# Inverse lengths and labels for two pairs in one transfer

**Profiler page.** How to read it: one execution, slowest core, us unless ns; L and a number is a source line. 1 busy time by engine, 2 the same in 40 slices (tenths; PEclk the granted TensorE clock), 3 DMA queues, 4 the chain that set the end, 5 groups by cost and what they waited for, 6 DMA issues and landing times.

```text
span 2733.9 us, 60001 instructions
## 1 busy us (share of the span) xinstructions
PE 2680.9 (98%) x15798; PEld 2206.8 (81%) x15798; DVE 2127.5 (78%) x5415; ACT 2115.3 (77%) x4906; POOL 1873.3 (69%) x1236
## 2 busy tenths in 40 slices
PE   6999999999999999999999999999999999999996
PEld 4888888888888888888888888888888888888885
DVE  5887787778777777777877877787777877777775
ACT  6777777777777777777777777777777777777775
POOL 4776767767676676766767667676666766667675
PEclk8999999999999999999999999999999999999998
DMA  8667676666666767676676666766667666676764
GB/s 278 196 182 190 185 192 189 189 199 190 191 190 188 197 190 193 175 195 198 187 196 181 189 184 183 192 190 191 191 177 211 190 191 191 177 208 185 193 176 127
DMA packets 246172, 520.47 MB, mean 190 GB/s; under 512 B 40872, under 2 KB 175888, under 8 KB 245753
## 3 DMA queue, kind: packets, MB, share of 16 engines
q1 hardware_dynamic: 245033, 513.33, 67.2%
q10 hardware_dynamic: 720, 2.48, 0.2%
HBM read 512.18 MB, written 3.52 MB: 189 GB/s over the span
## 4 chain that ended last, share of the span: by engine, by line
PE 97%; issue 1%; DMA 1%; DVE 0%; POOL 0%; SPq 0%; ACT 0%; POOLq 0%; DVEq 0%; ACTq 0%
PE banks L802 93%; PE banks L777 4%; DMA raw_all<-L_conv_train_feats 0%; PE banks L815 0%; DMA rkd<-rk_rows 0%; POOL tsc_all L504 0%; SPq L233 0%; DVE lo_all L642 0%; POOL prods L521 0%; POOL terms L535 0%; ACT sq_all L381 0%; DVE banks L713 0%; DVE banks L631 0%; DVE lo_all L724 0%; SPq L237 0%
## 5 line engine op out<-in xcount | busy, mean ns | idle before, releaser
L666 DVE CUSTOM_DVE_ANT_0 banks<-banks,labb 121x484 f32<-121x484 f32 x1920 | 1270.3, 668 | 552.7 <-ACT banks L400 546.6
L400 ACT ACTIVATE banks<-banks 121x484 f32<-121x484 f32 x1920 | 1077.9, 561 | 573.3 <-PE banks L802 561.6
L802 PE MATMUL banks<-hi_all,te_hi 128*121 128x484 f32 x3840 | 1472.5, 383 | 10.3 <-DVE lo_all L724 9.4
L802 PE MATMUL banks<-lo_all,te_hi 128*121 128x484 f32 x3840 | 1466.2, 382 | 0.0
L802 PE MATMUL banks<-hi_all,te_lo 128*121 128x484 f32 x3840 | 1156.3, 382 | 2.0 <-issue 1.9
L498 POOL TENSOR_TENSOR sumsq<-sq_all 128x484 f32<-128x484 f32 x484 | 597.2, 1234 | 805.9 <-DVE lo_all L642 805.5
L504 POOL TENSOR_TENSOR tsc_all<-raw_all,rkb 128x968 f32<-128x968 f32 x483 | 1103.9, 2285 | 30.9 <-DMA rkb<-rkd 29.8
L802 PEld LDWEIGHTS banks<-hi_all,te_hi 128*121 128x121 f32 x3840 | 700.3, 182 | 164.0 <-issue 22.9
L802 PEld LDWEIGHTS banks<-hi_all,te_lo 128*121 128x121 f32 x3840 | 700.0, 182 | 147.7 <-issue 4.8
L802 PEld LDWEIGHTS banks<-lo_all,te_hi 128*121 128x121 f32 x3840 | 700.0, 182 | 140.3
L642 DVE TENSOR_TENSOR lo_all<-tsc_all,hi_all 128x968 fp32r<-128x968 f32 x481 | 624.9, 1299 | 0.6 <-ACT hi_all L388 0.6
(11 more groups left out here) (68 smaller groups left out, 462.4 us busy)
## 6 DMA issues: line engine op xcount, KB each, us to landing
raw_all<-L_conv_train_feats SPq DMA_DIRECT2D x495, 484.0 KB, 7.2
rkb<-rkd SPq DMA_DIRECT2D x485, 242.0 KB, 6.9
labb<-labd SPq DMA_DIRECT2D x482, 228.8 KB
te_both<-L_conv_test_feat SPq DMA_DIRECT2D x17, 484.0 KB, 8.9
te_both<-L_conv_train_labels SPq DMA_DIRECT2D x32, 226.9 KB, 3.7
rkd<-rk_rows SPq DMA_DIRECT2D x260, 2.8 KB
te_rkb<-rkd SPq DMA_DIRECT2D x17, 242.0 KB, 5.3
one<-quotd SPq DMA_DIRECT2D x68, 58.6 KB
```

The lines of the kernel that those rows point to most:

```text
L400: act.activation(bank, bank, ACT.Exp, accum_out=column(den, par, s, t)).then_inc(exped, 1)
L666: dve.tensor_tensor_reduce(out=s_bank[(s * JT + t) % BANKS], in0=s_bank[(s * JT + t) % BANKS], in1=labb[s % LAB][:, :], scale=1.0, scalar=0.0,
L802: mm = pe.matmul(s_bank[(s * JT + t) % BANKS], te_part(te, par, c, t), part[:, c, :], start=(k == 0), stop=(k == 5))
```

**Starting point.**

| | before |
|---|---|
| time, median of 3 | 2737.48 us |
| the profiled execution: time / span | 2736.42 / 2733.9 us |
| granted TensorE clock, mean | 0.993 |
| busy share of the span: TensorE, VectorE, ScalarE, GpSimd | 98%, 78%, 77%, 69% |
| time of the DMA queue's packets, as a share of 16 engines | 67.2% |
| DMA packets: in all / under 2 KB | 246172 / 175888 |
| the chain that ended last: TensorE | 97% |

**Task.**

```python
NMEM, NSEQ, C, WF, HF = (30, 16, 256, 22, 22)          # p2 = 22 * 22 = 484
tr = tr / jnp.sqrt(jnp.einsum('bij,bij->bj', tr, tr))[:, None, :]
te = te / jnp.sqrt(jnp.einsum('bij,bij->bj', te, te))[:, None, :]
sim = jnp.einsum('bij,bik->bjk', te, tr).reshape(nseq, p2, nmem, p2).transpose(2, 0, 1, 3)
labels_down = _bilinear(train_labels, (wf, hf)).reshape(nmem, nseq, p2)
p = jax.nn.softmax(softmax_temp * sim, axis=3)
pmt_down = jnp.einsum('mnij,mnj->mni', p, labels_down).reshape(nmem, nseq, wf, hf)
pmt = _bilinear(pmt_down, (wl, hl))
mean, std = jnp.mean(pmt, axis=0), jnp.std(pmt, axis=0, ddof=1)
return jnp.exp(20 / (1 + std ** 2) - 20) * mean + test_scores
```

**Modification.** Two neighbouring rows of 484 inverse lengths, and two of labels, are spread by one transfer, with a run of 3872 bytes to each partition in place of 1936. The buffers of two pairs lie next to each other. SyncE issues both kinds at even pairs alone: inverse lengths for the pairs 6 and 7 ahead (5 ahead before), labels for the pairs 2 and 3 ahead (2 ahead before). The waits change with it: `mulled` at q + 4 (q + 2 before), `summed` through pair q - 1 (q - 2 before), the roots' way to memory at the first pair of a round (the second before). At the start the third spread also waits for pair 1's multiply.

```diff
-SPREAD = 5
+SPREAD = 6
...
-        rkb = [sb(f"rkb{s}", [P, PIX]) for s in range(RK)]
+        rkb_all = sb("rkb_all", [P, RK * PIX])
+        rkb = [rkb_all[:, s * PIX:(s + 1) * PIX] for s in range(RK)]
...
-        labb = [sb(f"labb{s}", [JP, PIX]) for s in range(LAB)]
+        labb_all = sb("labb_all", [JP, LAB * PIX])
+        labb = [labb_all[:, s * PIX:(s + 1) * PIX] for s in range(LAB)]
...
-            def spread(s, b):
-                sp.dma_start(rkb[s % RK][:, :], rkd[b % 2, s % U:s % U + 1, :].broadcast_to((P, PIX))).then_inc(rkb_in[s % RK], 16)
+            def spread(s):
+
+                two = rkd[s // U % 2:s // U % 2 + 1, s % U:s % U + 2, :].rearrange("b r k -> b (r k)")
+                sp.dma_start(rkb_all[:, s % RK * PIX:(s % RK + 2) * PIX], two.broadcast_to((P, 2 * PIX))).then_inc(rkb_in[s % RK], 16)
...
             def spread_labels(s, par):
-                sp.dma_start(labb[s % LAB][:, :],
-                             labd[par, s % NMEM:s % NMEM + 1, :].broadcast_to((JP, PIX))).then_inc(labb_in[s % LAB], 16)
+                two = labd[par:par + 1, s % NMEM:s % NMEM + 2, :].rearrange("b r k -> b (r k)")
+                sp.dma_start(labb_all[:, s % LAB * PIX:(s % LAB + 2) * PIX],
+                             two.broadcast_to((JP, 2 * PIX))).then_inc(labb_in[s % LAB], 16)
...
-            spread(0, 0)
-            spread(1, 0)
+            spread(0)
             sp.wait_ge(labd_out, 32)
-            for q in range(LABELS):
-                spread_labels(q, 0)
-            spread(2, 0)
-            spread(3, 0)
+            spread_labels(0, 0)
+            spread(2)
             sp.wait_ge(laid, 1)
-            spread(4, 0)
+            sp.wait_ge(mulled, 2)
+            spread(4)
...
-                    sp.wait_ge(mulled, q + (SPREAD - RK + 1))
-                    if u == U - SPREAD:
-                        sp.wait_ge(rk_out, (n2 * (TWO // U) + b) * 64 + 64)
-                        if i == 2:
-                            spread_test(b)
-                    spread(s + SPREAD, (s + SPREAD) // U)
-                    if (s + LABELS) % NMEM == 0:
-                        sp.wait_ge(labd_out, n * 32 + 64)
-                    sp.wait_ge(summed, q * JT + (SUMMED0 + JT * (LABELS - LAB + 1)))
-                    spread_labels(s + LABELS, (s + LABELS) // NMEM % 2)
+                    if s % 2 == 0:
+                        sp.wait_ge(mulled, q + (SPREAD - RK + 2))
+                        if u == 0:
+                            sp.wait_ge(rk_out, (n2 * (TWO // U) + b) * 64 + 64)
+                            if i == 2:
+                                spread_test(b)
+                        spread(s + SPREAD)
+                        if (s + LABELS) % NMEM == 0:
+                            sp.wait_ge(labd_out, n * 32 + 64)
+                        sp.wait_ge(summed, q * JT + (SUMMED0 + JT * (LABELS - LAB + 2)))
+                        spread_labels(s + LABELS, (s + LABELS) // NMEM % 2)
...
-                pool.wait_ge(rkb_in[s % RK], loads * 16)
+                pool.wait_ge(rkb_in[s % RK // 2 * 2], loads * 16)
...
-                        dve.wait_ge(labb_in[s % LAB], n2 * (TWO // LAB * 16) + (s // LAB * 16 + 16))
+                        dve.wait_ge(labb_in[s % LAB // 2 * 2], n2 * (TWO // LAB * 16) + (s // LAB * 16 + 16))
```

More of the change, by code:

```diff
@@ L366, in _ @@
                 sp.wait_ge(tr_in[s], (PAIRS // RAW + 1) * 16)
-            for q in range(PAIRS, PAIRS + SPREAD):
+            for q in range(PAIRS, PAIRS + SPREAD, 2):
                 sp.wait_ge(rkb_in[q % RK], (q // RK + 1) * 16)
-            for q in range(PAIRS, PAIRS + LABELS):
+            for q in range(PAIRS, PAIRS + LABELS, 2):
                 sp.wait_ge(labb_in[q % LAB], (q // LAB + 1) * 16)
```

**Predicted.** The prediction took TensorE to bound the loop, busy 499.40 of 500 us. It counted nothing in the loop and 1 us at the start: 2737.5 + 1 = 2738.5 us, with a range of 2735.5 to 2742.5.

**Effect.**

| | before | after |
|---|---|---|
| time, median of 4 | 2736.73 us (2735.87 to 2738.38) | 2762.93 us (2761.0 to 2765.82) |
| the profiled execution: time / span | 2736.42 / 2733.9 us | 2761.0 / 2758.6 us |
| time of the DMA queue's packets, as a share of 16 engines | 67.2% | 65.2% |
| DMA packets: in all / under 2 KB | 246172 / 175888 | 179504 / 48963 |

What follows compares the result with a forecast made beforehand.

Steps and rivals of the forecast that it cites:

- none of the transfers lies on TensorE's path: In the loop: the change removes only work of the DMA and SyncE queues, so it is worth nothing visible.
- the copy of pair 0's lengths: At the start: ScalarE's copy, leading to the first matmul, waits up to 1.6 us more; estimated 1 us.
- The loads behind the third spread: At the start: they wait for pair 1's multiply, starting at about 35.3 instead of 31.93; the first lands at about 42.5.
- the square that wants the first of them: At the start: wants its load at 42.27, just before it lands, but sits behind filled banks; nothing counted.
- The labels: In the loop: asked for two pairs ahead, 11 us, sometimes some 3 less; a spread lands in 6.9, so in time.
- The rival: Each six-pair round: late labels make VectorE lag, delaying TensorE 0.3 us, 2762 us; slower by over 0.2% had chance 0.09.

**Why the prediction was wrong.**

**The main cause.** The kernel became 26 us slower (2736.73 to 2762.93 us) because the transfers for the loop's last pairs now fill the DMA engines when TensorE's instructions for the jump back to the loop's head have to come through the same engines. At the first jump the DMA share in the microseconds ahead of it rose from 3% to 97%, the block of instructions came 2.1 us later in TensorE's round, at 372.8 us, and TensorE stood still from 373.7 to 375.6. At each of the seven jumps the block came 2.0 to 3.6 us later than before, and the first matmul followed it by 2.8 to 3.0 us. A jump costs 3.2 us more at the mean, the seven 22.3 us in all, and rounds without a jump are as long as before (33.07 and 33.06 us). With only the last two loads of the loop moved ahead of the spread, and so out of that stretch, the kernel took 2743.63 us and its profiled execution 2738.64 us, without the gap at that first jump and with TensorE's waits inside the loop back at 3.1 us in all (2.7 before). With 1.45 MB of useless copies put into that stretch of the kernel before, it took 2754.52 us; with the same copies half a loop earlier, 2735.83 us.

**The step that failed.** The prediction said that none of the transfers lies on TensorE's path, so that in the loop the change is worth nothing that can be seen. It looked at the transfers' data alone, and those do come in time. What it left out is that the DMA engines' idle stretches were of use: TensorE's own instructions came through one of them, once in each of the loop's passes. TensorE's busy share of 99.9% over 500 us before hid this, although two jumps lie in that stretch: they were nearly free because the engines happened to be idle, and the blocks came just in time. Once a block came later, the delay went straight into TensorE's time.

**Part of the price is the clock.** At five of the seven jumps the matmuls right behind the jump ran slower. At the second jump TensorE stood for 3.0 us, and the windows of the kernel after show the granted clock at 0.56 and 0.59, so for most of that time at the lower of its two levels (1.2 of 2.4 GHz), and back at 1.00 from 716 on:

```profile
712.00:714.00 2.00, 1.80 (x5) 1.48 (x6) 0.00 (x0) 0.00 (x0) 0.00 (x0) 0.56 0.09 22
714.00:716.00 2.00, 2.00 (x7) 1.63 (x6) 0.31 (x1) 1.00 (x3) 0.00 (x0) 0.59 0.10 22
716.00:718.00 2.00, 2.00 (x10) 1.65 (x10) 2.00 (x5) 1.23 (x3) 0.32 (x1) 1.00 0.98 254
```

The 72 matmuls behind this jump took 17.57 us, against 16.24 us behind the first jump before, which had no gap: 1.3 us on top of the gap. The first and the sixth jump keep the clock at 1.00. TensorE's waits inside the loop, as the view of waits lists them, grew from 2.1 + 0.6 to 9.4 + 8.5 us, by 15.2; with 5 x 1.3 this makes 21.7 of the 22.3 us.

**Why the lengths more than the labels.** A transfer for two pairs has to wait until both buffers are free, so SyncE now stands until GpSimd has multiplied pair 61, and everything behind it in SyncE's order stands too. Then 1.9 MB go out in one go 8 us ahead of the jump; before, the last of the loop were a spread at 357.56 and labels and a load at 363, all through by 367. With the lengths alone in pairs the kernel took 2758.38 us, with the labels alone 2745.35 us.

**The start.** It was said that the copy of pair 0's lengths waits for the doubled transfer, for up to 1.6 us and by estimate 1 us. The copy began at 33.20 in place of 30.98, 2.2 us later and so past the 1.6 us given as the most, and the first matmul at 38.18 in place of 36.37: right in kind, and 1.8 us in place of 1 in size. The loads behind the third spread were forecast at 35.3 and began at 35.93; the square that wants the first of them moved from 42.27 to 43.70, less than TensorE did, so they cost nothing, as was said.

**The labels.** They were said to come in time although they are asked for a pair later. They did: VectorE waited 1.2 us for them in the whole run, once. The rival, that late labels cost 0.3 us in each of 80 rounds, gave 2762 us, the time that was measured, but not its cause: nothing was lost in rounds without a jump.

**What stays open.** With the last loads moved ahead, executions lay between 2736.7 and 2744.86 us, and the profiled one, at 2738.64, waits no longer at its jumps than the kernel before, within 0.4 us in all. What the longer ones lose wasn't seen. Nothing in the profile names the engine of the DMA queue q8 that brings the blocks. That it is TensorE's is read from its times: at each of the seven jumps of the changed kernel TensorE goes on 2.8 to 3.0 us behind a block of it. When TensorE asks for a block is not shown either.

**What to carry to other kernels.**

In this kernel a loop's jump back needed the DMA engines for its instructions. So look at what SyncE has issued in the last microseconds ahead of the jump as at any transfer on the critical path, and keep that stretch free: order loads with much lead before transfers that must wait. A transfer that serves two buffers waits for the later of them, and so does all that stands behind it in the same queue; what was spread evenly then goes out in bursts. Where the view of waits names a releaser that the same instruction did not need in another trace, look at the instruction queues.

**What the runs showed of the hardware.**

- Instruction blocks share the 16 engines with data and can be held up by it: with the data queue at 86% a block came 4.1 us later on the trace's axis (372.8 and 368.7) than with idle engines, 2 us of which are the later start.
- From the start of a block's packet to the first matmul behind the jump it took 2.8 to 3.0 us at each jump of the changed kernel: 372.8 to 375.62 and 709.3 to 712.20 at the first two, and 370.2 to 372.99 with the labels alone in pairs. In the kernel before the block came 2.8 us ahead at the first jump (368.7 and 371.45) without a stop of TensorE; 3.0 us ahead at the second (702.1 and 705.05) went with a stop of 0.1 us.
- Spreads of 484 KB in runs of 3872 bytes landed in 4.3 us at the median, those of 242 KB in runs of 1936 bytes in 6.9 us; the queue ahead of them differed as well, so this isn't the runs' length alone.
